# A fused tokenizer, attention and FFN kernel: the FFN input's transposes one step later on TensorE, and GpSimd's edge differences behind the second half of q and k

## The chip, the cores and the metric

The kernel runs on one core of one Trainium2 chip. TensorE (PE in the rows, with PEld for its weight loads), VectorE (DVE), ScalarE (ACT), GpSimd (POOL) and SyncE (SP, which here only issues transfers) each run their own instructions in the order in which these were written, and wait for one another at semaphores. The metric is the device time of one execution in microseconds, as a median of several runs.

## The reference, cut to what matters

One transformer layer over 32 sequences of 333 rows by 256. The first 256 rows of a sequence come from a 256x256 image, the last 77 are text.

```python
out = conv2x2(images, KERNEL)                       # two 2x2 edge filters (a Roberts cross)
tok = clip(sum(abs(out), axis=1), 0.0, 1.0)         # 32 x 256 x 256
h = concatenate([tok, txt], axis=1)                 # 32 x 333 x 256
h = h + attention(layernorm(h), ...)                # 16 heads of 16, a distance bias per head
h = h + ffn(layernorm(h), ...)                      # x2 @ W1 -> relu -> square -> @ W2, ternary weights

def layernorm(x):  return (x - mean(x)) / sqrt(var(x) + 1e-5)
def attention(x):  probs = softmax(q @ k.T / 4 - slope * |i - j|);  return (probs @ v) @ W_out.T + b_out
```

All is computed in float32 accuracy: matrix products use operands split into a high and a low part.

## The kernel before, in words

**Iterations and steps.** A loop runs over the sequences, software-pipelined: in iteration `it` the attention of sequence `it` ("own") runs together with the projection and the FFN of sequence `it - 1` ("prev"), the result of `it - 2` ("late"), q, k and v of `it + 1` ("next") and the tokens of `it + 2` ("load"). Iterations 2 to 29 are one hardware loop, the ones before and after it are written out. Each iteration has 16 steps. In a step TensorE makes three score units, each a 333-column block of scores for two heads in one of three PSUM slots: units for the row maximum ("max", emptied by VectorE's reduction, line 758) and units for the probabilities ("exp", emptied by ScalarE, line 603). An even step has max t0, exp t0, max t1 (slots 0, 1, 2), an odd one exp t1, max t2, exp t2. After the units come the step's general pieces by the table `GENERAL` (lines 48 to 65), which goes for TensorE, ScalarE and VectorE alike.

**General pieces.** Each fills one of two PSUM banks, which alternate down the table; a piece may start when the piece two places before it has been taken out of its bank. Those that matter here: `x2t0`, `x2t1` transpose the normalized FFN input x2 (PE line 1052; ScalarE takes the high part, line 571, then VectorE the low part, line 752); `otok0` transposes head outputs (PE line 1070; VectorE's reciprocal and product, lines 812 and 814); `qk3` and `v01` are projections (line 1060); `ffn0` to `ffn7` are the FFN's first product (line 1060; even ones taken by ScalarE's relu, line 565, odd ones by VectorE's, line 852), `y0` to `y2` its second. `ffn0` waits until both `x2t` pieces are taken.

**VectorE** walks the same table. At step 5 it normalizes x2 (three instructions, line 775) once GpSimd has made the reciprocal deviation. At steps 3, 7, 11 and 15 it splits the finished maxima in four small dependent instructions (lines 785, 787, 790, 792). At steps 3 and 7 it writes the high part of q and k (line 859, first and second half), at 5 and 8 the middle part (line 865).

**GpSimd** runs a fixed list per iteration (lines 514 to 545): the final sum, the rest and the low part of the first half of q and k (lines 504, 511), the edge differences of the image (lines 484, 485), `h_bias` (line 532, which waits for a transfer from the iteration's own `h_old`), the rest of the second half, the sum of the edges (line 491, after ScalarE's absolute value, line 596), the tokens (line 497), the low part of the second half, and the four low parts of the FFN's squares (line 478). `ffn4` and `ffn5` are taken out only when the first low square is done, because they write over its input.

**SyncE** issues every transfer in one list; it waits for the second half's low part before the last transfers of that half.

Of the kernel before, what the change touches and what calls it, by code (L numbers as in the profile page):

```python
# [51 lines left out]
    3: [("qk1", "next"), ("proj0", "prev")],  # L52
    4: [("proj1", "prev"), ("qk2", "next")],
    5: [("pv0", "own"), ("mt2", "own")],
    6: [("x2t0", "prev"), ("qk3", "next")],
    7: [("x2t1", "prev"), ("v01", "next"), ("otok0", "own")],
    8: [("ffn0", "prev"), ("ffn1", "prev")],
    9: [("pv1", "own"), ("ffn2", "prev"), ("mt3", "own")],
    10: [("otok1", "own"), ("ffn3", "prev"), ("v2", "next")],
# [27 lines left out]
def parts_of(it):  # L87

    if not isinstance(it, int):
        return ("own", "prev", "late", "next", "load")  # L90
    here = (("own", 0 <= it < B), ("prev", 1 <= it <= B), ("late", 2 <= it <= B + 1), ("next", it < B - 1),
            ("load", it < B - 2), ("weights", it == 0))
    return tuple(p for p, on in here if on)


def has(part, it):
    return part in parts_of(it)
# [32 lines left out]
def exp_of(it, p):  # L130
    return (it, p) if has("own", it) else None
# [17 lines left out]
def early_fusion_kernel(nc, x, txt, wqkvT, bqk, q_scale, bv, woT, bo, fast_bT, w_fc, w_proj, uT, v, gate, q_rows,  # L149
                        k_rows, out):  # L150
    ctx = ExitStack()
    with ctx:
# [157 lines left out]
        def wait_alone(eng, semaphore, value):  # L310

            eng.wait_ge(semaphore, value)
            if not isinstance(value, int):
                eng.sem_inc(waits_met, 1)

        def step_taken(eng, name, it, back=0):

            wait_alone(eng, drained[BANK_OF[name]], bank_uses_before(name, it, back) + 1)
# [15 lines left out]
        def iterations(eng, body):  # L334

            for it in range(-1, LOOP_FIRST):
                body(it)
            with eng.Fori(LOOP_FIRST, LOOP_END) as it:
                body(it)
            for it in range(LOOP_END, B + 2):  # L340
                body(it)
# [109 lines left out]
        @block.gpsimd  # L451
        def _(pool):
            pool.memset(imgA[:, :, :], 0.0)
            pool.memset(imgB[:, :, :], 0.0)
            pool.memset(h_new[:, :, :], 0.0).then_inc(consts_ready, 1)
            pool.iota(steps_i[:, 0:P], pattern=[[1, P]], base=0, channel_multiplier=-1)
            pool.iota(steps_i[:, P:2 * P], pattern=[[-1, P]], base=0, channel_multiplier=1).then_inc(pool_step, 1)
            pool.memset(mhalf[:, :], -0.5)
            pool.memset(ident[:, :], 0.0).then_inc(pool_step, 1)
            pool.memset(oT[:, :], 1.0)  # L460
            pool.memset(row_max[:, :, :, :], 0.0)
            pool.memset(v_next[:, :, :, HD:HD + 1], 1.0)
            pool.memset(v_next[:, :, :, HD + 1:32], 0.0).then_inc(consts_ready, 1)
            pool.wait_ge(pool_step, 2)
            pool.affine_select(out=ident[:, :], in_=ident[:, :], compare_op=ALU.not_equal, fill=1.0,
                               base=0, pattern=[[-1, P]], channel_multiplier=1).then_inc(consts_ready, 1)

            def make_rstd(k, n):

                wait_alone(pool, moments_done[k], n + 1)  # L470
                pool.tensor_scalar(var_eps[:, k, :], moments[:, k, :, 1], EPS, None, ALU.add).then_inc(eps_added[k], 1)  # L471
                pool.wait_ge(eps_added[k], n + 1)
                pool.tensor_tensor(rstd[:, k, :], var_eps[:, k, :], mhalf[:, :], ALU.pow).then_inc(rstd_ready[k], 1)  # L473

            def low_squares(it, m):

                wait_alone(pool, square_high, (it - 1) * 4 + m // 2 + 1)
                pool.tensor_tensor(act_T[1][:, m:m + 2, :], relu_T[:, m % 4:m % 4 + 2, :],  # L478
                                   act_T[0][:, m:m + 2, :].bitcast(F32), ALU.subtract).then_inc(squares_ready, 1)

            def differences(n):

                wait_alone(pool, images_loaded, n * 64 + 64)
                pool.tensor_tensor(edges[:, 0, :, :], imgA[:, :, 0:IMG], imgB[:, :, 1:IMG + 1], ALU.subtract)
                pool.tensor_tensor(edges[:, 1, :, :], imgB[:, :, 0:IMG], imgA[:, :, 1:IMG + 1],
                                   ALU.subtract).then_inc(edges_ready, 1)

            def sum_edges(n):

                wait_alone(pool, edges_abs, n + 1)  # L490
                pool.tensor_tensor(edges[:, 0, :, :], edges[:, 0, :, :], edges[:, 1, :, :],
                                   ALU.add).then_inc(edges_sum, 1)

            def image_tokens(n):

                wait_alone(pool, edges_sum, n + 1)
                pool.tensor_scalar(h_new[:, 0:2, :], edges[:, 0, :, :], 0.0, 1.0, ALU.max,
                                   ALU.min).then_inc(tokens_ready, 1)

            def rest(nxt, half):  # L500

                wait_alone(pool, high_ready, 2 * nxt + half + 1)
                two = slice(2 * half, 2 * half + 2)
                pool.tensor_tensor(qk[:, two, :], qk[:, two, :], qk_parts[:, 0, two, :],  # L504
                                   ALU.subtract).then_inc(rest_ready, 1)

            def low_part(nxt, half):

                wait_alone(pool, middle_ready, 2 * nxt + half + 1)
                two = slice(2 * half, 2 * half + 2)  # L510
                pool.tensor_tensor(qk_parts[:, 2, two, :], qk[:, two, :], qk_parts[:, 1, two, :],
                                   ALU.subtract).then_inc(low_part_ready, 1)

            def body(it):
                nxt = it + 1
                if has("late", it):

                    step_taken(pool, "y2", it)
                    pool.tensor_tensor(y_sb[:, :, :], y_sb[:, :, :], h_mid[:, :, :], ALU.add).then_inc(y_summed, 1)  # L519
                if has("next", it):  # L520
                    rest(nxt, 0)
                if has("prev", it):
                    make_rstd(1, it - 1)
                if has("next", it):
                    low_part(nxt, 0)
                if has("load", it):
                    differences(it + 2)
                if has("next", it):
                    if has("own", it):

                        wait_alone(pool, h_old_loaded, it * 16 + 16)
                    pool.tensor_tensor(h_bias[:, :, :], h_new[:, :, :],
                                       bias_bc[:, 1:2, :].to_broadcast([P, NT, D]),
                                       ALU.add).then_inc(h_bias_ready, 1)
                    rest(nxt, 1)
                if has("load", it):
                    sum_edges(it + 2)
                    image_tokens(it + 2)
                if has("next", it):
                    low_part(nxt, 1)  # L540
                if has("prev", it):
                    for m in (0, 2, 4, 6):
                        low_squares(it, m)
                if has("load", it):
                    make_rstd(0, it + 2)

            differences(0)
            sum_edges(0)
            image_tokens(0)
            pool.wait_ge(qkv_loaded, 16 * 7)  # L550
            pool.partition_broadcast(bias_bc[:, :, :].rearrange("p a d -> p (a d)"), bias_row[:, 0:2 * D],
                                     channels=P).then_inc(rows_ready, 1)
            pool.partition_broadcast(gate_bc[:, :], bias_row[:, 2 * D:2 * D + 1], channels=P).then_inc(rows_ready, 1)
            pool.wait_ge(rows_ready, 2)
            make_rstd(0, 0)
            iterations(pool, body)

        @block.scalar
        def _(act):
# [74 lines left out]
            def body(it):  # L634
                for s in range(STEPS):
                    p, second = s // 2, s % 2
                    for what, t, k in UNITS[second]:
                        if what == "exp" and (got := exp_of(it, p)):
                            exps(*got, t, k, second)
                    if s in SQUARE_STEPS and has("prev", it):  # L640
                        square(it, SQUARE_STEPS[s])
                    for name, part in GENERAL[s]:
                        if has(part, it):
                            take_general(name, it)
                    if s == 8 and has("load", it):
                        abs_edges(it + 2)

            abs_edges(0)
# [557 lines left out]
```

## Time and profile before

| | |
|---|---|
| time, median of 3 runs | 2112.42 us (2111.35 to 2112.54) |
| the profiled execution | 2116.46 us, span 2114.7 us |
| TensorE matmul busy | 1832.6 us, 87% of the span |
| VectorE, ScalarE, GpSimd busy | 67%, 48%, 37% |
| mean granted TensorE clock | 0.949 of full |

The busy shares are means over the whole span. How the engines wait for one another repeats in each iteration, so one iteration read in order of time tells more than the shares.

### The profile page before, as it was taken

The page shows a single profiled execution, that of the slowest core. Times are in us where ns is not written, and L with a number is a line of the kernel's source. Part 1 is how long each engine was busy: PE and PEld are TensorE (multiplying, and loading weights), DVE is VectorE, ACT ScalarE, POOL GpSimd, SP SyncE. Part 2 cuts the span into 40 slices and gives each one's busy share as a digit, 9 for nine tenths or more (in the row PEclk, how much of TensorE's full clock was granted, in tenths as well). Part 3 has the DMA queues.
Part 4 walks back from the last instruction along what each step waited for, and adds up shares of the span by engine and source line. Part 5 has one row for each costly group of instructions (what it writes and reads, how often), then busy time and mean ns, then how long its engine had stood idle before and what let it go on. Part 6 is the DMA issues. An engine that isn't in the chain of part 4 may idle for free.

```text
span 2114.7 us, 51473 instructions
## 1 busy us (share of the span) xinstructions
PE 1832.6 (87%) x15606; PEld 1435.1 (68%) x15606; DVE 1415.0 (67%) x2988; ACT 1007.2 (48%) x2401; POOL 785.4 (37%) x594
## 2 busy tenths in 40 slices
PE   2679888988988998888898889889888988989995
PEld 2347776767766776776776677677767767767765
DVE  3767676667666667766666776766677666667642
ACT  1135455545544554545455554555545554554551
POOL 4123333344343434433334443333344333334312
PEclk9589999999999999999999999999999999999997
DMA  3112222212222211222221222222122222212110
GB/s 102 53 37 73 73 76 69 67 47 71 75 73 71 67 56 61 72 72 77 68 67 45 74 74 72 77 68 68 54 66 72 73 76 69 67 50 68 64 40 13
DMA packets 169074, 138.44 MB, mean 65 GB/s; under 512 B 29673, under 2 KB 160283, under 8 KB 169019
## 3 DMA queue, kind: packets, MB, share of 16 engines
q1 hardware_dynamic: 169040, 138.00, 20.3%
q8 instruction: 20, 0.33, 0.1%
q14 instruction: 14, 0.11, 0.0%
HBM read 22.73 MB, written 10.91 MB: 16 GB/s over the span
## 4 chain that ended last, share of the span: by engine, by line
PE 50%; DVE 21%; issue 15%; ACT 6%; POOL 6%; DVEq 1%; SPq 1%; DMA 0%; POOLq 0%; ACTq 0%
PE bank L1060 26%; PE slot L1011 10%; PE bank L1032 6%; DVE row_max L758 6%; DVE x L775 4%; PE slot L1013 3%; POOL act_T_low L478 3%; ACT probsT L603 2%; PE bank L1052 2%; DVE stats L763 2%; POOL var_eps L471 2%; POOL rstd L473 1%; ACT o_normT_high L571 1%; DVE o_norm L814 1%; ACT relu_T L632 1%
## 5 line engine op out<-in xcount | busy, mean ns | idle before, releaser
L603 ACT ACTIVATE probsT<-slot 128x333 f32<-128x333 f32 (+1 forms) x1536 | 585.5, 446 | 576.7 <-PE slot L1013 576.4
L758 DVE TENSOR_REDUCE row_max<-slot 128x2 f32<-128x666 f32 (+1 forms) x768 | 628.8, 843 | 173.0 <-PE slot L1013 172.7
L1013 PEld LDWEIGHTS slot<-diagonal,ident_bf 128*128 128x128 bf16 (+1 forms) x3072 | 335.7, 109 | 137.6
L1013 PE MATMUL slot<-diagonal,ident_bf 128*128 128x128 bf16 (+1 forms) x3072 | 417.0, 218 | 0.0
L1011 PE MATMUL slot<-k_aug,q_aug 105*128 105x333 bf16 (+1 forms) x1536 | 363.7, 319 | 15.1 <-DVE row_max L758 12.5
L1011 PE MATMUL slot<-q_aug,k_aug 108*128 108x333 bf16 (+1 forms) x1536 | 369.7, 324 | 5.1 <-DVE row_max L758 5.1
L478 POOL TENSOR_TENSOR act_T_low<-relu_T,act_T_high 128x666 fp32r<-128x666 f32 x128 | 206.1, 1610 | 289.9 <-DVE act_T_high L901 289.9
L1032 PE MATMUL bank<-probsT,v_sb 128*32 128x333 f32 (+1 forms) x3072 | 244.3, 450 | 2.2 <-DVE w1T_low L665 2.2
L504 POOL TENSOR_TENSOR qk<-qk,qk_parts 128x666 f32<-128x666 f32 x64 | 93.7, 1465 | 407.6 <-DVE qk_parts L859 407.6
L1060 PE MATMUL bank<-w2T,act_T_high 128*128 128x256 f32 (+1 forms) x768 | 196.4, 293 | 20.6 <-POOL act_T_low L478 19.9
L519 POOL TENSOR_TENSOR x<-x,h_mid 128x768 f32<-128x768 f32 x32 | 58.2, 1819 | 349.9 <-DVE x L823 349.9
L1060 PE MATMUL bank<-w2T,act_T_low 128*128 128x256 f32 (+1 forms) x768 | 188.1, 283 | 0.0
L1060 PE MATMUL bank<-x2T_high,w1T_high 128*128 128x334 f32 x512 | 177.9, 347 | 2.6 <-DVE relu_T L852 1.3
L1060 PEld LDWEIGHTS bank<-w2T,act_T_high 128*128 128x128 f32 (+1 forms) x768 | 135.7, 177 | 45.0 <-issue 20.5
L1060 PE MATMUL bank<-x2T_low,w1T_high 128*128 128x334 f32 x512 | 163.8, 320 | 0.0
L1060 PE MATMUL bank<-x2T_high,w1T_low 128*128 128x334 f32 x512 | 163.3, 319 | 0.0
L1032 PEld LDWEIGHTS bank<-probsT,v_sb 128*32 128x32 f32 (+1 forms) x3072 | 87.8, 110 | 93.9 <-issue 53.9
L1011 PEld LDWEIGHTS slot<-k_aug,q_aug 105*128 105x128 bf16 (+1 forms) x1536 | 122.1, 108 | 33.9 <-DVE row_max L758 13.6
L1052 PE MATMUL bank<-ident,x 128*128 128x128 f32 x192 | 44.8, 356 | 113.4 <-DVE x L775 112.1
L1011 PEld LDWEIGHTS slot<-q_aug,k_aug 108*128 108x128 bf16 (+1 forms) x1536 | 116.6, 109 | 31.3 <-issue 13.2
L823 DVE TENSOR_TENSOR x<-bank,scale_bc 128x256 f32<-128x256 f32 (+1 forms) x96 | 40.6, 423 | 144.2 <-PE bank L1060 140.8
L1060 PEld LDWEIGHTS bank<-w2T,act_T_low 128*128 128x128 f32 (+1 forms) x768 | 135.8, 177 | 0.0
(122 smaller groups left out, 3350.0 us busy)
## 6 DMA issues: line engine op xcount, KB each, us to landing
q_aug<-qk_parts SPq DMA_DIRECT2D x768, 41.6 KB, 2.2
k_aug<-qk_parts SPq DMA_DIRECT2D x768, 41.6 KB, 2.2
v_sb<-v_next SPq DMA_DIRECT2D x32, 768.0 KB, 4.1
h_old<-h_bias SPq DMA_DIRECT2D x32, 384.0 KB, 2.7
imgA<-x_dram SPq DMA_DIRECT2D x32, 256.0 KB, 3.9
out_dram<-x SPq DMA_DIRECT2D x32, 256.0 KB
imgB<-x_dram SPq DMA_DIRECT2D x32, 128.0 KB, 3.6
imgB<-x_dram SPq DMA_DIRECT2D x32, 112.0 KB, 2.8
```

The costliest lines, as they stand in the source:

```text
L471: pool.tensor_scalar(var_eps[:, k, :], moments[:, k, :, 1], EPS, None, ALU.add).then_inc(eps_added[k], 1)
L478: pool.tensor_tensor(act_T[1][:, m:m + 2, :], relu_T[:, m % 4:m % 4 + 2, :], act_T[0][:, m:m + 2, :].bitcast(F32), ALU.subtract).then_inc( ...
L504: pool.tensor_tensor(qk[:, two, :], qk[:, two, :], qk_parts[:, 0, two, :], ALU.subtract).then_inc(rest_ready, 1)
L519: pool.tensor_tensor(y_sb[:, :, :], y_sb[:, :, :], h_mid[:, :, :], ALU.add).then_inc(y_summed, 1)
L603: last = act.activation(probsT[0:rows(t), h % RING, t, :], slot[k][0:rows(t), i, 0:S], ACT.Exp, scale=slope(h))
L758: dve.tensor_reduce(row_max[0:rows(t), (p // 2) % 2, t, 2 * (p % 2):2 * (p % 2) + 2], slot[k][0:rows(t), :, 0:S], AX.X, ALU.max).then_inc( ...
L775: last = dve.tensor_scalar(dst[:, t, :], src[:, t, :], moments[:, k, t, 0:1], rstd[:, k, t:t + 1], ALU.subtract, ALU.mult)
L1011: pe.matmul(slot[k][0:rows(t), i, 0:S], lhs, rhs, start=True, stop=False)
L1013: last = pe.matmul(slot[k][0:rows(t), i, here], ident_bf[0:rows(t), 0:rows(t)], diagonal[0:rows(t), int(what == "exp"), 0:rows(t)], start= ...
L1032: last = pe.matmul(ps[32 * j:32 * j + 32, 0:S], v_sb[0:rows(u), u, h, :], probsT[0:rows(u), h % RING, u, :], start=(u == 0), stop=(u == NT ...
L1052: last = pe.transpose(ps[:, t * P:(t + 1) * P], src[:, t, c * P:(c + 1) * P], ident[:, :])
L1060: last = pe.matmul(dst, lhs(a, c), rhs(b, c), start=(c == 0 and (a, b) == products[0]), stop=(c == n - 1 and (a, b) == products[-1]))
```

## The change

Two edits. In the table, `otok0` takes the place of `x2t0` at step 6, `x2t0` that of `x2t1` at step 7, and `x2t1` that of `otok0`; every piece keeps a place of the same bank. On GpSimd the two edge differences go from before `h_bias` to behind the rest of the second half, and ScalarE's absolute value of them from step 8 to step 9.

```diff
     5: [("pv0", "own"), ("mt2", "own")],
-    6: [("x2t0", "prev"), ("qk3", "next")],
-    7: [("x2t1", "prev"), ("v01", "next"), ("otok0", "own")],
+    6: [("otok0", "own"), ("qk3", "next")],
+    7: [("x2t0", "prev"), ("v01", "next"), ("x2t1", "prev")],
     8: [("ffn0", "prev"), ("ffn1", "prev")],
...
                 if has("next", it):
                     low_part(nxt, 0)
-                if has("load", it):
-                    differences(it + 2)
-                if has("next", it):
                     if has("own", it):
                         wait_alone(pool, h_old_loaded, it * 16 + 16)
...
                     rest(nxt, 1)
                 if has("load", it):
+                    differences(it + 2)
                     sum_edges(it + 2)
                     image_tokens(it + 2)
...
-                    if s == 8 and has("load", it):
+                    if s == 9 and has("load", it):
                         abs_edges(it + 2)
```

On TensorE, in the loop, from the last general piece of step 5 to the last of step 7. `ident,x` are the transposes of x2, `ident,oT` that of the head outputs, `xT_high,wqkv_high` is `qk3` and `wqkv_high,xT_high` is `v01`. Before:

```order
L1043 MATMUL bank<-ident_bf,max_parts 12x77
...
L1052 MATMUL bank<-ident,x 128x128 x3
L304 REGISTER_ALU
L1060 MATMUL bank<-xT_high,wqkv_high 128x334
...
L1011 MATMUL slot<-q_aug,k_aug 128x333 x2
...
L1052 MATMUL bank<-ident,x 128x128 x3
L304 REGISTER_ALU
L1060 MATMUL bank<-wqkv_high,xT_high 128x256
...
L1070 MATMUL bank<-ident,oT 128x128 x3
```

The same place in the changed kernel (its lines from 526 on have numbers lower by two):

```order
L1041 MATMUL bank<-ident_bf,max_parts 12x77
...
L1068 MATMUL bank<-ident,oT 128x128 x3
L304 REGISTER_ALU
L1058 MATMUL bank<-xT_high,wqkv_high 128x334
...
L1009 MATMUL slot<-q_aug,k_aug 128x333 x2
...
L1050 MATMUL bank<-ident,x 128x128 x3
L304 REGISTER_ALU
L1058 MATMUL bank<-wqkv_high,xT_high 128x256
...
L1050 MATMUL bank<-ident,x 128x128 x3
```

The head outputs' transpose and `qk3` now stand ahead of the first transpose of x2, and so do the three units of step 7.

On VectorE, in the loop, from the normalization at step 5 to the high part at step 7. Before:

```order
L775 TENSOR_SCALAR x<-h_mid,moments,rstd 128x256 x3
L758 TENSOR_REDUCE row_max<-slot 128x2 x2
...
L752 TENSOR_TENSOR x2T_low<-bank,x2T_high 128x384
...
L758 TENSOR_REDUCE row_max<-slot 77x2
L785 CAST max_parts<-row_max 128x3x4
...
L752 TENSOR_TENSOR x2T_low<-bank,x2T_high 128x384
...
L800 TENSOR_TENSOR v_next<-bank,bias_bc 128x32x16
...
L814 TENSOR_TENSOR o_norm<-bank,recip 128x3x64
...
L859 CAST qk_parts<-qk 128x666
```

Changed:

```order
L773 TENSOR_SCALAR x<-h_mid,moments,rstd 128x256 x3
L756 TENSOR_REDUCE row_max<-slot 128x2 x2
...
L812 TENSOR_TENSOR o_norm<-bank,recip 128x3x64
...
L756 TENSOR_REDUCE row_max<-slot 77x2
L783 CAST max_parts<-row_max 128x3x4
...
L750 TENSOR_TENSOR x2T_low<-bank,x2T_high 128x384
...
L798 TENSOR_TENSOR v_next<-bank,bias_bc 128x32x16
...
L750 TENSOR_TENSOR x2T_low<-bank,x2T_high 128x384
...
L857 CAST qk_parts<-qk 128x666
```

The head outputs' product moved ahead of step 7's maximum, and both low parts of x2 stand behind the split of the maxima.

On GpSimd, in the loop, from the low part of the first half of q and k to the first low square. Before:

```order
L511 TENSOR_TENSOR qk_parts<-qk,qk_parts 128x666
L312 ISA
L484 TENSOR_TENSOR edges<-imgA,imgB 128x512
L485 TENSOR_TENSOR edges<-imgB,imgA 128x512
L312 ISA
L532 TENSOR_TENSOR h_bias<-h_new,bias_bc 128x768
L312 REGISTER_ALU
L504 TENSOR_TENSOR qk<-qk,qk_parts 128x666
L312 REGISTER_ALU
L491 TENSOR_TENSOR edges<-edges 128x512
L497 TENSOR_SCALAR h_new<-edges 128x512
```

Changed:

```order
L511 TENSOR_TENSOR qk_parts<-qk,qk_parts 128x666
L312 ISA
L529 TENSOR_TENSOR h_bias<-h_new,bias_bc 128x768
L312 REGISTER_ALU
L504 TENSOR_TENSOR qk<-qk,qk_parts 128x666
L312 ISA
L484 TENSOR_TENSOR edges<-imgA,imgB 128x512
L485 TENSOR_TENSOR edges<-imgB,imgA 128x512
L312 REGISTER_ALU
L491 TENSOR_TENSOR edges<-edges 128x512
L497 TENSOR_SCALAR h_new<-edges 128x512
```

The differences are out of the place behind the low part of the first half and stand right ahead of the sum of the edges.

## Rows read from the trace of the kernel before

**Rows 1.** Who waited for whom: us in total, times, longest us

```profile
PE bank L1052 <- DVE x L775: 112.1, 32, 4.4
```

**Rows 2.** One iteration by windows: us, busy (instructions) by engine, PEclk, DMA

```profile
1418.67:1422.33 3.66, 0.00 (x1) 0.00 (x1) 3.66 (x4) 0.43 (x2) 3.23 (x3) 1.00 0.21 63
1422.33:1429.91 7.58, 7.54 (x51) 6.19 (x52) 5.22 (x13) 3.16 (x8) 1.80 (x1) 0.77 0.20 75
...
1452.64:1483.78 31.14, 26.58 (x246) 21.25 (x247) 21.21 (x46) 13.53 (x34) 9.74 (x9) 1.00 0.27 86
```

**Rows 3.** Windows: the second stretch of rows 2 in another iteration

```profile
1052.50:1061.06 8.56, 8.56 (x51) 7.28 (x52) 5.14 (x13) 3.16 (x8) 1.80 (x1) 0.66 0.18 67
```

**Rows 4.** Timeline, TensorE: first and 29th start of x2's transposes: start, us, instruction

```profile
183.77 0.44 PE L1052 MATMUL bank<-ident,x 128*128 128x128 f32 x2 [3.24 <-DVE x L775]
...
1915.92 0.68 PE L1052 MATMUL bank<-ident,x 128*128 128x128 f32 x2 [3.66 <-DVE x L775]
```

**Rows 5.** Timeline, VectorE, the same iteration, steps 5 to 7

```profile
1418.56 3.49 DVE L775 TENSOR_SCALAR x<-h_mid,moments,rstd 128x256 f32<-128x256 f32 x3 [1.32 <-POOL rstd L473]
1421.97 1.60 DVE L758 TENSOR_REDUCE row_max<-slot 128x2 f32<-128x666 f32 x2
1423.55 0.56 DVE L752 TENSOR_TENSOR x2T_low<-bank,x2T_high 128x384 fp32r<-128x384 f32 x1
1425.55 0.85 DVE L758 TENSOR_REDUCE row_max<-slot 77x2 f32<-77x666 f32 x1 [1.45 <-PE slot L1013]
...
1427.49 0.17 DVE L792 TENSOR_TENSOR max_parts<-max_rest,max_parts 128x12 bf16<-128x12 f32 x1
1427.74 0.56 DVE L752 TENSOR_TENSOR x2T_low<-bank,x2T_high 128x384 fp32r<-128x384 f32 x1
...
1428.95 0.22 DVE L812 RECIPROCAL recip<-bank 128x12 f32<-128x12 f32 x1
1429.32 0.36 DVE L814 TENSOR_TENSOR o_norm<-bank,recip 128x192 f32<-128x192 f32 x1
```

**Rows 6.** Timeline, GpSimd, the same iteration

```profile
1418.27 1.45 POOL L511 TENSOR_TENSOR qk_parts<-qk,qk_parts 128x666 bf16<-128x666 f32 x1
...
1425.17 1.80 POOL L532 TENSOR_TENSOR h_bias<-h_new,bias_bc 128x768 f32<-128x768 f32 x1 [3.26 <-DMA h_old<-h_bias]
...
1437.60 1.61 POOL L478 TENSOR_TENSOR act_T_low<-relu_T,act_T_high 128x666 fp32r<-128x666 f32 x1
```

**Rows 7.** Timeline, iteration 30, which has no differences: GpSimd

```profile
1973.81 1.45 POOL L511 TENSOR_TENSOR qk_parts<-qk,qk_parts 128x666 bf16<-128x666 f32 x1
1981.23 1.83 POOL L532 TENSOR_TENSOR h_bias<-h_new,bias_bc 128x768 f32<-128x768 f32 x1 [5.98 <-DMA h_old<-h_bias]
```

**Rows 8.** Timeline, iteration 30: VectorE

```profile
1973.93 2.12 DVE L775 TENSOR_SCALAR x<-h_mid,moments,rstd 128x256 f32<-128x256 f32 x3 [1.15 <-issue]
...
1981.38 1.70 DVE L792 TENSOR_TENSOR max_parts<-max_rest,max_parts 128x12 bf16<-128x12 f32 x1
```

**Rows 9.** Windows of iteration 30: two idle stretches of TensorE and what follows each

```profile
1974.37:1976.10 1.73, 0.00 (x1) 0.00 (x0) 1.73 (x4) 0.42 (x2) 0.88 (x1) 1.00 0.22 62
1976.10:1979.88 3.78, 3.78 (x18) 3.09 (x19) 1.93 (x3) 1.70 (x4) 0.00 (x0) 0.55 0.17 58
1982.06:1983.70 1.64, 0.00 (x2) 0.03 (x1) 1.64 (x3) 0.00 (x0) 1.00 (x1) 1.00 0.25 74
1983.70:1987.16 3.46, 3.46 (x28) 3.06 (x28) 2.97 (x6) 1.24 (x3) 1.47 (x1) 1.00 0.21 63
```

**Rows 10.** Timeline, ScalarE, the iteration of rows 5, steps 8 to 11

```profile
1431.47 1.05 ACT L596 ACTIVATE edges<-edges 128x1024 f32<-128x1024 f32 x1
...
1436.48 0.42 ACT L565 ACTIVATE max_rows<-bank 12x333 bf16<-12x333 f32 x1
...
1442.81 0.44 ACT L565 ACTIVATE relu_T<-bank 128x333 f32<-128x333 f32 x1
```

**Rows 11.** Timeline, TensorE, the same iteration, start of `ffn6`

```profile
1444.39 0.40 PE L1060 MATMUL bank<-x2T_high,w1T_high 128*128 128x334 f32 x1
```

## The prediction, made before the changed kernel ran

> **What bounds the kernel now.** I read the list of waits first, then one iteration as windows, then the timelines of its engines. The list has one long wait of TensorE on another engine that comes back in every iteration: the transposes of x2 wait for VectorE's normalization [rows 1]. The windows show its size: for 3.66 us TensorE does nothing while VectorE is busy all the time, and in the 7.58 us behind it the granted clock is 0.77, a mixture of the levels 2.4 and 1.2 GHz [rows 2]. Another iteration is longer there, 8.56 us at 0.66 [rows 3]. The stretch ends where `ffn0` starts. The window from `y0` to the next transposes has the full clock [rows 2]; it lies outside the moved pieces, and I leave its length as it is. So TensorE is what the iteration queues for, except in this one hole, where VectorE's chain decides.
>
> The iteration of rows 2 takes 1483.78 - 1422.33 = 61.45 us from one x2 to the next. The mean over 28 periods is (1915.92 - 183.77) / 28 = 61.86 us [rows 4]. The 0.41 us between them I read as the longer stretches at the low clock, as in rows 3.
>
> **The first edit: what is late once the wait is gone.** TensorE reaches the end of step 6's units at 1418.67, and x2 is ready at 1418.56 + 3.49 = 1422.05 [rows 2, 5]. The transposes start 0.28 us later, at 1422.33; I use this 0.28 for each hand-over to TensorE. In the changed order TensorE has `otok0` and `qk3` to do meanwhile: 9 matmuls, at 7.54 / 51 = 0.15 us and 0.77 of the clock about 1.0 us, at most 1.3 us [rows 2]. Then it asks for slot 0, which VectorE empties only behind the normalization. So the wait doesn't go; it becomes shorter and moves to step 7's first unit. VectorE's chain, step by step:
>
> - Normalization. In iteration 30, without differences, the same three instructions take 2.12 us and end 1976.05 - 1975.26 = 0.79 us behind the end of GpSimd's low part [rows 7, 8]. Here that ends at 1418.27 + 1.45 = 1419.72 [rows 6], so x2 is ready at 1420.51, 1.54 us sooner. This is what the second edit gives. Beside two-input work of GpSimd such instructions of VectorE seem to wait for GpSimd's to end.
> - The two maxima of step 6: 1.60 us from 1420.43 to 1422.03; the first is done after 0.85 us, at 1421.28 [rows 5]. TensorE goes on at 1421.56, after 1.6 to 1.9 us of waiting instead of 3.66.
> - `otok0`'s reciprocal and product, now ahead of step 7's maximum: from 1428.95 to 1429.68, 0.73 us, so until 1422.76 [rows 5]. Step 7's maximum has its scores by about then (1421.56, two units of four matmuls at some 0.1 us each, and 0.3 us to hand over).
> - Maximum and split to the first low part of x2: 1427.74 - 1425.55 = 2.19 us, then 0.56 us, so 1424.95 to 1425.51 [rows 5].
> - `x2t1` can then use the bank: 1425.79. From the start of a transpose to its low part's start 1423.55 - 1422.33 = 1.22 us, and 0.56 us, so 1427.57 [rows 2, 5]. `ffn0` at 1427.85 instead of 1429.91.
>
> That is 2.06 us for the iteration shown. The chain is VectorE's, so if the clock stays up the 0.41 us of longer slow stretches go too: 2.5 us per iteration.
>
> **The second edit: GpSimd's list gets late.** The differences now need step 7's high part, but the rest of the second half ahead of them waited for that anyway, and the sum of the edges waits for ScalarE. ScalarE's absolute value moves behind step 9's last piece, which ends at 1436.48 + 0.42 = 1436.90, and ends at 1437.95 instead of 1432.52 [rows 10]. In the trace it takes 1437.60 + 1.61 - 1432.52 = 6.69 us from there to the end of the first low square [rows 6, 10], through the sum, the tokens and the second half's low part, whose order is the same. So that square is done at 1444.64 instead of 1439.21, 5.43 us later against `ffn0`. There were 1442.81 - 1439.21 = 3.60 us of slack to `ffn4`'s relu on ScalarE [rows 10]; 1.8 us are missing. Behind the waiting relu stand the exps of step 12 and the square of the next pair; TensorE's `ffn6` waits for its bank: 1444.64 + 0.2 + 0.44 + 0.28 = 1445.56 instead of 1444.39 [rows 10, 11], 1.2 us. VectorE's relu of `ffn5` is held by the same square. The cost is between 0 (all absorbed before `y0`) and 1.8 us (passed on whole); I take 1.25 us, by the row of `ffn6`, since its chain runs through the squares to `y0`.
>
> The Trainium skill, "SBUF — State Buffer", section "SBUF: two separate sides", says the port pair that VectorE's second input or fast mode shares with GpSimd is an exclusive lock that the first to start keeps for its whole instruction. The rows agree: 3.49 against 2.12 us, and a split instruction of 1.70 us beside `h_bias` [rows 5, 8]. It speaks against this edit, because the differences now stand beside step 8's middle part and the late low part beside step 11's split.
>
> By the trace alone, a middle part held for one difference has the wait of step 9's units behind it, and step 11's split is held only while `ffn5` has to wait for the same late square: nothing beyond the 1.25 us. SyncE issues its transfers in the same order; the late low part is asked for only by the last two of ten and more transfers behind step 11's scores, and I cost it at nothing. Without that cover it would hold the next iteration's first maxima. The absolute value in front of step 10's exps delays slot 1, which step 11 needs: nothing. The values of images and `h_bias` are used much later: nothing.
>
> **Sum.** 2.5 - 1.25 = 1.25 us in each of 29 iterations (1 to 29), 36 us. Iteration 30 has the edit on TensorE only and may win 2 us, iteration 31 may lose as much, because there x2 is ready early. The profiled execution took 2116.46 us (span 2114.7); 2080 remains. It ran 4.0 us above the median of 2112.42, so the median should be 2076 us.
>
> **Rivals.**
> 1. The late squares are absorbed, by waits that stand in `y0`'s way anyway. Then 29 x 2.5 = 72 us go: 2040 us. For it speaks that only one square of four is late by itself; against it that `ffn6` has its start fixed by the relu.
> 2. The clock still falls. Iteration 30 shows both: 1.73 us of idle TensorE followed by a stretch at 0.55, 1.64 us followed by one at 1.00 [rows 9]; my 1.6 to 1.9 us lie between. The stretch costs 3.78 x 0.45 = 1.7 us of TensorE's work, of which about half lies beside VectorE's chain: 0.85 us, net 0.4 us, 12 us in all: 2100 us.
> 3. Slower: `h_bias` overtakes step 7's split. Its transfer sets its start, at 1425.17 [rows 6], and VectorE doesn't move it. The split's last instruction would start at 1422.76 + 1427.49 - 1425.55 = 1424.70 [rows 5], 0.47 us ahead. If my chain is more than 0.47 us too short, that instruction is held until 1425.17 + 1.80 = 1426.97, as iteration 30 shows it with 1.70 us [rows 7, 8], and the low part starts 2.3 us later. Then 1.25 - 2.3 = -1.05 us, 30 us more: 2143 us. Which of them starts first decides; for it speaks how thin the margin is, against it that GpSimd's start is fixed and later.
> 4. It doesn't do what it says: TensorE waits for slot 0 as long as it waited for x2, or the losses behind `ffn0` use up the gain: 2112 us.
>
> **How the numbers follow.** Forecast 0.45, rival 1 0.22, rival 2 0.15, rival 3 0.10, rival 4 0.08. The forecast's own range is 2056 to 2094 us (the square's cost between 0.6 and 1.9 us). The range for 8 times in 10 reaches to rivals 1 and 2: 2036 to 2104 us. Slower by over 0.2% (some 4 us, about what a measurement of this kernel can tell from no change) is rival 3 and a little of 4, 0.11; within it 0.07; faster 0.82.
>
> **What would show it.** Right: the normalization near 1.95 us; TensorE's wait at step 7's first unit for the row maximum, under 2 us; 9.3 us from the normalization's start to `ffn0` instead of 11.35; the full clock there; ScalarE's relu of `ffn4` waiting some 1.8 us for the low square, and the 1452.64 - 1429.91 = 22.73 us from `ffn0` to `y0` growing by 1.25 [rows 2]. Wrong: a split instruction of over 1 us at step 7 (rival 3), a granted clock under 0.9 behind step 7 (rival 2), or no growth between `ffn0` and `y0` (rival 1).

## The result: 2060 us instead of 2112, and the profile after

The changed kernel took 2059.82 us (median of 4 runs, 2057.04 to 2062.68) against 2112.48 us before on the same chip: ratio 0.9751, 95% interval 0.9733 to 0.9768. That is 52.7 us less, where 36 were forecast. The profiled execution went from 2114.7 to 2055.3 us of span.

Between the normalization's starts of iterations 1 and 30 lie 29 periods. After, that is (1917.05 - 173.88) / 29 = 60.11 us each, 61.86 before: 1.75 us less, 50.7 us in all. The rest of the 59.4 us between the two profiled executions lies outside: iteration 1's normalization starts 6.2 us sooner, and the tail behind iteration 30's start is 2.5 us shorter.

The windows of one iteration after (us; busy and instructions of PE, PEld, DVE, ACT, POOL; granted clock; DMA). They are the wait at step 7, from there to `ffn0`, `ffn0` to `y0`, and `y0` to the next such wait's end:

```profile
1437.66:1439.16 1.50, 0.00 (x1) 0.03 (x2) 1.50 (x4) 0.54 (x1) 0.00 (x0) 1.00 0.23 70
1439.16:1445.22 6.06, 5.00 (x42) 4.01 (x43) 4.53 (x12) 3.04 (x8) 1.81 (x1) 1.00 0.31 108
1445.22:1469.02 23.80, 21.64 (x189) 16.21 (x190) 17.36 (x35) 13.98 (x33) 15.08 (x11) 1.00 0.13 38
1469.02:1499.26 30.24, 27.84 (x256) 22.45 (x257) 20.30 (x47) 14.06 (x35) 7.58 (x7) 1.00 0.27 87
```

The 3.66 us hole of [rows 2] is 1.50 us, and the clock stays at 2.4 GHz behind it. The stretch from `ffn0` to `y0` is 23.80 us here, 1.07 more than in the iteration of [rows 2]; in the mean of the iterations it grew by 1.05.

VectorE in the same iteration, from the normalization to step 8's maxima:

```profile
1436.28 1.97 DVE L773 TENSOR_SCALAR x<-h_mid,moments,rstd 128x256 f32<-128x256 f32 x3 [1.32 <-POOL rstd L473]
1438.17 1.60 DVE L756 TENSOR_REDUCE row_max<-slot 128x2 f32<-128x666 f32 x2
1439.69 0.22 DVE L810 RECIPROCAL recip<-bank 128x12 f32<-128x12 f32 x1
1440.06 0.36 DVE L812 TENSOR_TENSOR o_norm<-bank,recip 128x192 f32<-128x192 f32 x1
1440.33 0.84 DVE L756 TENSOR_REDUCE row_max<-slot 77x2 f32<-77x666 f32 x1
...
1442.25 0.17 DVE L790 TENSOR_TENSOR max_parts<-max_rest,max_parts 128x12 bf16<-128x12 f32 x1
1442.56 0.56 DVE L750 TENSOR_TENSOR x2T_low<-bank,x2T_high 128x384 fp32r<-128x384 f32 x1
...
1444.38 0.56 DVE L750 TENSOR_TENSOR x2T_low<-bank,x2T_high 128x384 fp32r<-128x384 f32 x1 [0.67 <-ACT x2T_high L569]
```

It is the chain of the prediction: normalization 1.97 us instead of 3.49 [rows 5], the head outputs' product ahead of step 7's maximum, and the split free at 0.17 us. TensorE and GpSimd beside it:

```profile
1439.16 0.45 PE L1009 MATMUL slot<-q_aug,k_aug 108*128 108x333 bf16 x2 [1.50 <-DVE row_max L756]
...
1443.17 0.55 PE L1050 MATMUL bank<-ident,x 128*128 128x128 f32 x3 [0.75 <-DVE x2T_low L750]
...
1445.22 0.42 PE L1058 MATMUL bank<-x2T_high,w1T_high 128*128 128x334 f32 x1 [0.29 <-DVE x2T_low L750]
...
1460.43 0.42 PE L1058 MATMUL bank<-x2T_high,w1T_high 128*128 128x334 f32 x1 [0.51 <-ACT relu_T L563]
```

```profile
1442.99 1.81 POOL L529 TENSOR_TENSOR h_bias<-h_new,bias_bc 128x768 f32<-128x768 f32 x1 [5.53 <-DMA h_old<-h_bias]
...
1453.34 1.28 POOL L491 TENSOR_TENSOR edges<-edges 128x512 f32<-128x512 f32 x1 [3.98 <-ACT edges L594]
...
1458.14 1.60 POOL L478 TENSOR_TENSOR act_T_low<-relu_T,act_T_high 128x666 fp32r<-128x666 f32 x1
```

The wait for x2 turned into three shorter ones on VectorE, 1.50, 0.75 and 0.29 us; the fourth row is `ffn6`, held by ScalarE's relu. `h_bias` starts 0.74 us behind the start of the split's last instruction. ScalarE and VectorE where `ffn4` and `ffn5` are taken out:

```profile
1459.92 0.45 ACT L563 ACTIVATE relu_T<-bank 128x333 f32<-128x333 f32 x1 [1.68 <-POOL act_T_low L478]
```

```profile
1457.87 0.34 DVE L785 TENSOR_TENSOR max_rest<-row_max,max_parts 128x12 f32<-128x12 f32 x1
...
1458.67 1.10 DVE L790 TENSOR_TENSOR max_parts<-max_rest,max_parts 128x12 bf16<-128x12 f32 x1
1459.96 0.50 DVE L850 TENSOR_SCALAR relu_T<-bank 128x333 f32<-128x333 f32 x1 [0.19 <-POOL act_T_low L478]
```

ScalarE's relu of `ffn4` waits 1.68 us for the first low square. On VectorE two instructions of step 11's split take 0.34 and 1.10 us instead of 0.17: the first ends with the late low part, the last with that square. VectorE's relu of `ffn5` then still waits 0.19 us for the square, so the held split alone didn't make it late.

### The profile page after: what moved, and what is told of

It is laid out like the page before. It is cut to its first block, busy times and chain, and to the rows that moved or that the text cites. A ratio compares the mean times of both kernels' runs of the same rounds, so it can differ in the third digit from the quotient of the medians.

```text
span 2055.3 us, 51473 instructions
## 1 busy us (share of the span) xinstructions
PE 1792.9 (87%) x15606; PEld 1399.6 (68%) x15606; DVE 1396.6 (68%) x2988; ACT 998.5 (49%) x2401; POOL 788.3 (38%) x594
## 3 DMA queue, kind: packets, MB, share of 16 engines
HBM read 22.73 MB, written 10.91 MB: 16 GB/s over the span
## 4 chain that ended last, share of the span: by engine, by line
PE 37%; DVE 27%; issue 17%; POOL 8%; ACT 7%; DVEq 2%; SPq 1%; DMA 0%; POOLq 0%; ACTq 0%
PE bank L1058 20%; DVE row_max L756 9%; PE slot L1009 6%; PE bank L1030 6%; POOL act_T_low L478 5%; ACT probsT L601 3%; PE bank L1050 2%; PE slot L1011 2%; DVE stats L761 2%; DVE max_parts L790 2%; POOL var_eps L471 2%; DVE x L773 1%; DVE act_T_high L899 1%; DVE x2T_low L750 1%; POOL rstd L473 1%
## 5 line engine op out<-in xcount | busy, mean ns | idle before, releaser
L1011 PEld LDWEIGHTS slot<-diagonal,ident_bf 128*128 128x128 bf16 (+1 forms) x3072 | 325.2, 106 | 126.4
L1011 PE MATMUL slot<-diagonal,ident_bf 128*128 128x128 bf16 (+1 forms) x3072 | 407.5, 213 | 0.0
L1009 PE MATMUL slot<-q_aug,k_aug 108*128 108x333 bf16 (+1 forms) x1536 | 352.3, 311 | 51.7 <-DVE row_max L756 51.7
L1009 PE MATMUL slot<-k_aug,q_aug 105*128 105x333 bf16 (+1 forms) x1536 | 355.3, 313 | 18.4 <-DVE row_max L756 13.6
L1058 PE MATMUL bank<-x2T_high,w1T_high 128*128 128x334 f32 x512 | 178.4, 348 | 25.9 <-ACT relu_T L563 14.5
L1058 PEld LDWEIGHTS bank<-x2T_high,w1T_high 128*128 128x128 f32 x512 | 97.3, 190 | 54.1 <-issue 29.2
```

Of the source, the lines that this page charges most:

```text
L1009: pe.matmul(slot[k][0:rows(t), i, 0:S], lhs, rhs, start=True, stop=False)
L1011: last = pe.matmul(slot[k][0:rows(t), i, here], ident_bf[0:rows(t), 0:rows(t)], diagonal[0:rows(t), int(what == "exp"), 0:rows(t)], start= ...
L1058: last = pe.matmul(dst, lhs(a, c), rhs(b, c), start=(c == 0 and (a, b) == products[0]), stop=(c == n - 1 and (a, b) == products[-1]))
```

## The experiments

Each kernel was run on the chip beside the kernel before. The segments in the table are means over iterations 1 to 29 of one profiled execution of each kernel, read from the timelines: from the normalization's start to `ffn0`, and from `ffn0` to `y0`. The third, from `y0` to the next normalization, was 27.32 to 27.36 us in every kernel. The kernel before took 2112.48 us beside the change, 2114.34 beside experiments 1 to 4 and 2111.38 beside 5 to 8; each ratio is to the runs beside it.

| kernel | to `ffn0` | to `y0` | period | median us | ratio to before (95%) |
|---|---|---|---|---|---|
| before | 11.78 | 22.72 | 61.86 | 2112.48 | 1 |
| the change | 9.00 | 23.77 | 60.11 | 2059.82 | 0.9751 (0.9733 to 0.9768) |
| 1 table alone | 12.02 | 22.75 | 62.10 | 2119.84 | 1.0028 (1.0002 to 1.0053) |
| 2 GpSimd alone | 10.25 | 23.76 | 61.36 | 2090.43 | 0.9907 (0.9876 to 0.9938) |
| 3 first square first | 9.02 | 22.74 | 59.07 | 2034.93 | 0.9634 (0.9600 to 0.9668) |
| 4 table, `h_bias` late | 10.97 | 22.75 | 61.07 | 2093.17 | 0.9900 (0.9865 to 0.9935) |
| 5 low part behind x2 | 8.00 | 22.73 | 58.08 | 2004.05 | 0.9495 (0.9445 to 0.9545) |
| 6 GpSimd, `h_bias` late | 9.76 | 23.76 | 60.87 | 2077.99 | 0.9871 (0.9805 to 0.9937) |
| 7 as 5, `h_bias` late | 8.00 | 22.74 | 58.07 | 2002.48 | 0.9487 (0.9434 to 0.9539) |
| 8 the change again | 9.02 | 23.77 | 60.14 | 2061.43 | 0.9778 (0.9731 to 0.9825) |

**1. The table's edit alone.** The kernel before with the three changed lines of `GENERAL`:

```diff
-    6: [("x2t0", "prev"), ("qk3", "next")],
-    7: [("x2t1", "prev"), ("v01", "next"), ("otok0", "own")],
+    6: [("otok0", "own"), ("qk3", "next")],
+    7: [("x2t0", "prev"), ("v01", "next"), ("x2t1", "prev")],
```

> The table's edit alone; GpSimd's list and ScalarE's absolute value as before. Theory L (the two edits work only together, because the differences beside the normalization hold each of its three instructions): the normalization takes 3.49 us again, VectorE's chain is 1.5 us later than in the changed kernel, and with that step 7's split meets h_bias (6.6 us behind the normalization's start) and one of its two-input instructions takes over 1 us. From the normalization's start to ffn0 about 12.2 us instead of 11.78 before; from ffn0 to y0 22.7 us as before. Period 62.3 us: 2115 to 2135 us, not faster. Rival T (the order on TensorE is what gains, since otok0 and qk3 fill the wait): 10.4 us to ffn0, period 60.5 us, 2073 us or less.

The median is 5.5 us above that of the kernel before, a difference at the edge of what these runs can tell; the period is 0.24 us longer. It is not faster, as theory L forecast. VectorE and GpSimd in one iteration:

```profile
1422.25 3.51 DVE L775 TENSOR_SCALAR x<-h_mid,moments,rstd 128x256 f32<-128x256 f32 x3 [1.32 <-POOL rstd L473]
...
1429.30 1.43 DVE L787 TENSOR_TENSOR max_rest<-row_max,max_parts 128x12 f32<-128x12 f32 x1
```

```profile
1428.86 1.83 POOL L532 TENSOR_TENSOR h_bias<-h_new,bias_bc 128x768 f32<-128x768 f32 x1 [3.25 <-DMA h_old<-h_bias]
```

The normalization is as long as before, and the split's second instruction, alone 0.17 us, ends just as `h_bias` ends. In each of iterations 2 to 29 one of the split's two-input instructions is held like this, for 0.97 to 1.63 us. Theory L holds; T, the order on TensorE by itself, falls.

**2. GpSimd's and ScalarE's edit alone.** The changed kernel with the table of before:

```diff
-    6: [("otok0", "own"), ("qk3", "next")],
-    7: [("x2t0", "prev"), ("v01", "next"), ("x2t1", "prev")],
+    6: [("x2t0", "prev"), ("qk3", "next")],
+    7: [("x2t1", "prev"), ("v01", "next"), ("otok0", "own")],
```

> GpSimd's and ScalarE's edit alone; the table as before. Theory L: the normalization takes 1.97 us, TensorE waits 2.1 us instead of 3.66 for x2; from ffn0 to y0 23.8 us as in the changed kernel. The split of step 7 comes at about the time of h_bias; where it is held, ffn0 comes 11.3 us behind the normalization's start and the period is 62.4 us, about 2128 us; where it just escapes, 9.0 to 9.8 us, about 2065 to 2090 us. Rival G (all of the gain is the normalization's, and the table gives nothing): 9.0 us, 2060 us, the same as the changed kernel.

Both of theory L's cases occur, and the median of 2090 us is a mixture of them: in iterations 3 to 29, `ffn0` comes about 8.98 us behind the normalization's start 12 times and about 11.37 us 15 times, the latter in just the iterations in which the clock fell on the way. An iteration of each kind, VectorE, and GpSimd's `h_bias` in the first:

```profile
606.50 0.85 DVE L756 TENSOR_REDUCE row_max<-slot 77x2 f32<-77x666 f32 x1 [0.63 <-PE slot L1011]
...
607.81 0.17 DVE L785 TENSOR_TENSOR max_rest<-row_max,max_parts 128x12 f32<-128x12 f32 x1
...
608.44 0.17 DVE L790 TENSOR_TENSOR max_parts<-max_rest,max_parts 128x12 bf16<-128x12 f32 x1
```

```profile
608.55 1.82 POOL L529 TENSOR_TENSOR h_bias<-h_new,bias_bc 128x768 f32<-128x768 f32 x1 [5.52 <-DMA h_old<-h_bias]
```

```profile
1343.96 0.85 DVE L756 TENSOR_REDUCE row_max<-slot 77x2 f32<-77x666 f32 x1 [2.00 <-PE slot L1011]
...
1345.27 1.21 DVE L785 TENSOR_TENSOR max_rest<-row_max,max_parts 128x12 f32<-128x12 f32 x1
```

TensorE's wait for x2 in the second, and windows of both with the granted clock (the third number from the end):

```profile
1340.19 0.54 PE L1050 MATMUL bank<-ident,x 128*128 128x128 f32 x3 [2.12 <-DVE x L773]
```

```profile
603.00:611.00 8.00, 6.08 (x52) 5.27 (x53) 6.47 (x16) 3.10 (x8) 1.85 (x2) 1.00 0.28 98
1340.00:1350.00 10.00, 8.16 (x55) 6.85 (x56) 7.10 (x14) 3.76 (x9) 1.99 (x2) 0.83 0.23 80
```

Where the clock stays, the split's last instruction starts 0.11 us ahead of `h_bias` here, and 0.03 to 0.13 us ahead in the 12 iterations. Where the clock falls behind TensorE's wait of 2.12 us, step 7's scores come late, VectorE waits 2.00 us for them instead of 0.63, and the split is held. Rival G is right for the undisturbed iterations alone: there GpSimd's and ScalarE's edit gives 8.98 us, close to the 8.94 us of the change with the table.

**3. The first low square ahead of the sum of the edges.** The changed kernel with

```diff
                 if has("load", it):
                     differences(it + 2)
+                if has("prev", it):
+                    low_squares(it, 0)
+                if has("load", it):
                     sum_edges(it + 2)
...
-                    for m in (0, 2, 4, 6):
+                    for m in (2, 4, 6):
```

> The changed kernel with the first low square put ahead of the sum of the edges in GpSimd's list. Theory S (the 1.06 us that the stretch from ffn0 to y0 grew by are the first low square's lateness, through the relus of ffn4 and ffn5): that stretch goes back to 22.7 us, ScalarE's wait at ffn4's relu goes, period 59.05 us, 29 x 1.06 = 31 us less than the changed kernel: 2029 us. Rival A (it is ScalarE's absolute value in step 9 that holds its exps, or the lock between the late low part and step 11's split): the stretch stays at 23.8 us and the time at 2060 us.

The stretch from `ffn0` to `y0` is back at 22.77 us in the window of an iteration:

```profile
1414.29:1423.23 8.94, 6.38 (x54) 5.14 (x52) 7.41 (x16) 4.11 (x11) 2.99 (x2) 1.00 0.29 97
1423.23:1446.00 22.77, 21.43 (x190) 16.17 (x190) 16.44 (x35) 14.13 (x33) 15.11 (x11) 1.00 0.13 40
```

`ffn4`'s relu no longer waits, although ScalarE's absolute value still stands in step 9:

```profile
1435.50 0.76 ACT L633 ACTIVATE relu_T<-relu_T 128x666 f32<-128x666 f32 x1
1436.15 0.44 ACT L566 ACTIVATE relu_T<-bank 128x333 f32<-128x333 f32 x1
```

and in step 11's split the instruction beside the late low part is held as in the changed kernel, the last one isn't:

```profile
1435.88 0.32 DVE L788 TENSOR_TENSOR max_rest<-row_max,max_parts 128x12 f32<-128x12 f32 x1
...
1436.67 0.17 DVE L793 TENSOR_TENSOR max_parts<-max_rest,max_parts 128x12 bf16<-128x12 f32 x1
```

The period is 1.04 us shorter and the median 2035 us, where 2029 were expected. Theory S holds in its main point, that the first low square's lateness is the cost, and rival A falls: the absolute value stands where it stood, and so does the low part beside the split. What this run doesn't separate is the two ways in which the late square acted, as the result that the relus wait for and as the instruction that held the split's last one; both went.

**4. The table's edit alone, with `h_bias` out of the split's way.** The kernel of experiment 1 with

```diff
+                    rest(nxt, 1)
                     if has("own", it):
                         wait_alone(pool, h_old_loaded, it * 16 + 16)
                     pool.tensor_tensor(h_bias[:, :, :], h_new[:, :, :],
                                        bias_bc[:, 1:2, :].to_broadcast([P, NT, D]),
                                        ALU.add).then_inc(h_bias_ready, 1)
-                    rest(nxt, 1)
```

> The table's edit alone as in the first of these, and h_bias moved behind the rest of the second half in GpSimd's list, so that step 7's split can't meet it. Theory L: the split is free, the chain is just 1.5 us longer than in the changed kernel, 10.5 us from the normalization's start to ffn0; ffn0 to y0 22.7 us; some 0.3 us for a falling clock; period 60.6 to 61 us: 2077 to 2090 us, clearly faster than the table's edit alone. Rival T: no difference from the table's edit alone.

It is clearly faster than the table's edit alone, 2093 instead of 2120 us and 61.07 instead of 62.10 us a period, so the meeting with `h_bias` cost the table's edit 1.03 us per iteration. The time lies 3 us above the expected range, because the clock cost 0.49 us in the mean and not 0.3. TensorE's wait at step 7, and the windows to `ffn0` and to `y0`:

```profile
1460.21 0.45 PE L1011 MATMUL slot<-q_aug,k_aug 108*128 108x333 bf16 x2 [3.04 <-DVE row_max L758]
```

```profile
1455.80:1466.88 11.08, 7.72 (x54) 6.67 (x52) 9.05 (x16) 4.18 (x11) 3.36 (x3) 0.85 0.25 85
1466.88:1489.64 22.76, 21.42 (x190) 16.16 (x190) 17.09 (x35) 14.21 (x33) 14.74 (x10) 1.00 0.12 36
```

Behind this wait of 3.04 us the clock falls in 23 of iterations 2 to 29 (0.85 granted here); where it stays, the stretch to `ffn0` is 10.48 us, the 1.54 us of the normalization above the change's 8.94.

**5. Nothing of GpSimd's beside the normalization.** The kernel of experiment 3, and before the first half's low part

```diff
+                if has("prev", it):
+                    wait_alone(pool, x2_ready, it)
                 if has("next", it):
                     low_part(nxt, 0)
```

> The kernel with the first square put first, and the low part of the first half of q and k behind the normalization as well (GpSimd waits for x2 before it). Theory L (the 0.9 us that the normalization still takes beyond its own 1.05 us are the low part beside it): normalization 1.05 us, TensorE's wait for slot 0 falls from 1.50 to about 0.6 us, 8.0 us from the normalization's start to ffn0, period 58.15 us, 2008 us. h_bias comes 1.1 us later and may hold the rest of the second half by 1.2 us, which VectorE has 0.9 us of slack for. Rival B (the chain is bound by something else than the normalization's length, or the later low part and h_bias give it back): 9.0 us, 2035 us.

VectorE's normalization and TensorE's wait at step 7:

```profile
1399.89 1.06 DVE L778 TENSOR_SCALAR x<-h_mid,moments,rstd 128x256 f32<-128x256 f32 x3 [1.32 <-POOL rstd L473]
```

```profile
1401.86 0.45 PE L1014 MATMUL slot<-q_aug,k_aug 108*128 108x333 bf16 x2 [0.60 <-DVE row_max L761]
```

The normalization is 0.91 us shorter than in experiment 3, as expected, and `ffn0` comes after 8.03 us in all of iterations 2 to 29, instead of 8.94. The period is 0.99 us shorter: the other 0.08 us are the clock, which fell in 5 iterations of experiment 3 and in none here. The chain is bound by the normalization's length; rival B falls.

**6. GpSimd's edit without the table, `h_bias` out of the way.** The kernel of experiment 2 with the edit of experiment 4.

> GpSimd's and ScalarE's edit without the table, and h_bias behind the rest of the second half, so that the split can't meet it. Theory M (the table's worth is only that the split keeps clear of h_bias): every iteration near the 9.0 us to ffn0 that the undisturbed iterations of the second experiment show, 2060 us as the changed kernel. Rival K (the table also keeps TensorE's wait short enough for the clock): 9.0 us where the clock stays and some 10.3 us where it falls, mean 9.6 us, period 60.7 us, 2075 us.

An iteration with the clock up and one where it fell, from the normalization to `ffn0`:

```profile
1451.68:1460.68 9.00, 6.07 (x54) 5.15 (x52) 7.48 (x16) 3.51 (x10) 1.16 (x1) 1.00 0.28 96
1511.85:1522.02 10.17, 7.63 (x54) 6.19 (x52) 7.47 (x16) 3.68 (x10) 1.15 (x1) 0.83 0.23 81
```

Rival K holds, mean 9.76 us: nothing meets `h_bias`, but with TensorE's wait at 2.12 us, as in experiment 2, the clock falls in 20 of iterations 2 to 29 and costs 1.17 us each time (10.15 instead of 8.98). With the table it falls in 5 of 29 and costs 0.51 us (9.45 instead of 8.94).

**7. Experiment 5 with `h_bias` behind the rest of the second half**, the edit of experiment 4.

> The first of these with h_bias behind the rest of the second half. If h_bias holds that rest in the first of these, this is 0.3 to 0.6 us per iteration faster, 1990 to 2000 us; if not, the same within 0.2 us per iteration.

GpSimd's rest of the second half in experiment 5, held by `h_bias`, and here:

```profile
1409.91 1.46 POOL L504 TENSOR_TENSOR qk<-qk,qk_parts 128x666 f32<-128x666 f32 x1
```

```profile
1407.73 1.46 POOL L504 TENSOR_TENSOR qk<-qk,qk_parts 128x666 f32<-128x666 f32 x1 [5.56 <-DVE qk_parts L862]
```

Counted from the normalization's start, `h_bias` delays that rest by 1.67 us (10.02 against 8.35) and VectorE's middle part of q and k by 1.0 us. The period doesn't show it, 58.07 against 58.08 us: VectorE has the slack. It has the lowest median of all, 2002 us; 5 and 7 can't be told apart.

**8. The changed kernel again**, beside experiments 5 to 7, with no edit.

> The changed kernel once more, on the same chip as these: 2060 us, period 60.1 us, the clock falling in some 6 of 29 iterations. For comparison with the others of this call.

2061.43 us, 60.14 us a period, and the clock falls on the way to `ffn0` in 6 iterations instead of 5: the difference of 0.03 us a period and 1.6 us in all is what a repetition shows.

## Why the prediction was right, point by point

**The time moved as forecast, by 1.45 times the size.** 2059.82 us lies in the range, 16 us below the forecast. The likeliest case is the one that occurred, with its steps. The period fell by 1.75 us where 1.25 were forecast; these 0.50 us are 14.5 of the 16 us, and the next three points account for 0.46 of them (0.35 - 0.09 + 0.20).

**The chain to `ffn0`.** Normalization 1.95 us forecast, 1.97 measured; TensorE's wait 1.6 to 1.9 us against 1.50; `ffn0` 9.29 us behind the normalization's start against 8.94 where the clock stays. The difference of 0.35 us, 10 us over 29 iterations, is in the hand-overs. Of it 0.11 us lie ahead of the first low part of x2: I added VectorE's rows end to end, and here they overlap by some 0.1 us at several joints. The other 0.23 us are one hand-over to TensorE. The prediction took 0.28 us for each, but the transposes of `x2t1` start 0.05 us behind the end of the low part that frees their bank (1442.56 + 0.56 and 1443.17 above). The kernel before shows the same 0.05 us in the iteration of [rows 5], between the low part that ends at 1428.30 and the transposes of `otok0`:

```profile
1428.35 0.55 PE L1070 MATMUL bank<-ident,oT 128*128 128x128 f32 x3
```

The 0.28 us hold behind the normalization and ahead of `ffn0`.

**The clock.** I let the longer low-clock stretches go and gave their return 0.15. They return in 5 of 29 iterations, for 0.51 us each, 0.09 us in the mean. The experiments show how close this was. Of the 28 iterations from 2 to 29, the clock fell, with the changed order on TensorE, behind a wait of 3.04 us in 23 (experiment 4), of 1.50 us in 5 and of 0.60 us in none (experiment 5); with the old order, behind 2.12 us in 20 (experiment 6) and behind 3.66 us in all (the kernel before).

**The low square.** Forecast 5.43 us late and 1.8 us short for `ffn4`; measured 5.2 us late against `ffn0`, a wait of 1.68 us, and 1.05 us of cost instead of 1.25. The 0.20 us are 5.8 us of the total. That the late square is the cost is shown by experiment 3, which takes its lateness away and gains 1.04 us. The way to `y0` was only half foreseen, and that the size fits is in part luck. The row of `ffn6`, by which the prediction set its 1.25 us, gives 1.17 us; measured, `ffn6` starts only 0.73 us later against `ffn0` (15.21 us behind it instead of 14.48). The rest comes in a second wait of TensorE, at step 13, for VectorE, whose instructions from the relu of `ffn5` on come 1.0 to 1.1 us later than in experiment 3. In the changed kernel and in experiment 3:

```profile
1466.60 0.31 PE L1041 MATMUL bank<-ident_bf,max_parts 128*12 128x128 bf16 x3 [0.74 <-DVE o_normT_low L750]
```

```profile
1443.57 0.32 PE L1044 MATMUL bank<-ident_bf,max_parts 128*12 128x128 bf16 x3 [0.42 <-DVE o_normT_low L753]
```

So TensorE waits for VectorE's relu of `ffn5` and what stands behind it, which the prediction named but gave no price.

**Outside the periods** I had let iteration 30's gain of 2 us and iteration 31's loss of 2 us cancel; measured are 2.6 us won and 3.0 us lost. The profiled execution of the change starts iteration 1's normalization at 173.9 us. The other profiles have 172.6 to 180.5 us there, and what they have in common isn't clear: the table alone has 180.5, the table with `h_bias` late 172.8. The tail behind iteration 30's start differs by 2.3 us between the two profiles of the changed kernel alone (138.2 and 140.5). So these 6.2 and 2.5 us of the profiled difference aren't shown to be the change's; the periods by themselves give 50.7 of the 52.7 us between the medians. What sets the start stays open.

**What each edit gives** was the step that the prediction had only half. It put down the normalization's 1.54 us to the second edit and the rest to the first, as if they added up. Alone they give +0.24 and -0.50 us per period, together -1.75. The reason is rival 3's mechanism, which decides in the edits taken singly: the split must start its two-input instructions before `h_bias` starts, some 6.7 us behind the normalization's start, or else it waits until `h_bias` ends. The table alone gets there too late; GpSimd's edit alone escapes by about 0.1 us, and only while the clock is up; both together escape by 0.74 us (forecast 0.47). With `h_bias` out of the way (experiments 4 and 6) the edits give -0.79 and -0.99 us by themselves, -1.78 added up, close to the -1.75 of both together: it is the meeting with `h_bias` that keeps them from adding up. (The kernel before with `h_bias` late wasn't run; there, in iterations 2 to 29, the split meets the end of `h_bias` in five and is held by at most 0.17 us.) Where the clock stays and nothing meets `h_bias`, the table's order gains next to nothing on the stretch to `ffn0` (8.98 us without it in experiment 2, 8.94 with it). Its worth is a shorter wait of TensorE, behind which the clock falls less often, and the margin to `h_bias`.

**The lock.** The Trainium skill, "SBUF — State Buffer", section "SBUF: two separate sides", names an exclusive lock that the first to start keeps. The runs agree: 3.51, 1.97 and 1.06 us for the same three instructions with three, one and no GpSimd instructions beside them, and held split instructions of up to 1.7 us [rows 8] that end within 0.1 us of the GpSimd instruction beside them.

## What to carry to other kernels

A wait of one engine is worth what the engine that it waits for can do sooner: move work into the hole, but look also for what makes the other engine late, here instructions of GpSimd beside VectorE's. Two edits may pay more together than each by itself adds up to; test each alone, and look for the margin (here some tenths of a microsecond to one instruction on another engine) that decides. An instruction list that is moved back has a tail: follow the last result of the list to whoever waits for it, since one reordered line (experiment 3) gave over half as much again as the change (1.04 beside 1.75 us a period).

## What the runs showed that was not expected

Moving one instruction of 1.45 us on GpSimd by 1.6 us (experiment 5) took 0.9 us per iteration off a kernel whose TensorE was 88% busy, and the full clock was granted in all of iterations 2 to 29. A VectorE instruction of 12 columns, 0.17 us by itself, took up to 1.7 us beside GpSimd's [rows 8], and in experiment 1 it cost 1.03 us a period. The same kernel alternated between two period lengths (about 60.1 and 62.5 us in experiment 2), by whether the clock fell in that iteration and, with it, whether the split met `h_bias`.
